# Attention scores in two places of two banks, row scores in three banks, value products in two bursts

**Profiler page.** The page is one execution under the profiler, slowest core; times in us unless marked ns, Lnnn a source line. Parts: engine busy times, 40 slices in busy tenths (PEclk is TensorE's granted clock), DMA queues, the critical chain, the costliest instruction groups (busy, mean ns, idle before and its releaser), DMA issues.

```text
span 1306.7 us, 39328 instructions
## 1 busy us (share of the span) xinstructions
PE 1143.6 (88%) x15183; PEld 761.5 (58%) x15183; DVE 1015.5 (78%) x2186; ACT 789.7 (60%) x1595; POOL 376.0 (29%) x1054
## 2 busy tenths in 40 slices
PE   3488999989999999999999999999988777876775
PEld 3467888864555555555555555555544555655554
DVE  7653645548998989988998898988848887888874
ACT  0031212222888887888888888888846766665774
POOL 1000101011121121211212122121105677775673
PEclk9688999996999999999999999999987988887978
DMA  7246787651322403224042240422301021220100
GB/s 240 62 48 211 202 217 228 199 165 38 71 58 47 88 23 74 62 44 88 22 80 55 49 84 22 84 52 75 84 9 41 19 72 53 59 67 13 50 28 28
DMA packets 83295, 104.94 MB, mean 80 GB/s; under 512 B 18184, under 2 KB 71081, under 8 KB 81035
## 3 DMA queue, kind: packets, MB, share of 16 engines
q1 hardware_dynamic: 83026, 102.39, 30.9%
q0 software_dynamic: 96, 0.20, 0.0%
HBM read 64.03 MB, written 37.81 MB: 78 GB/s over the span
## 4 chain that ended last, share of the span: by engine, by line
PE 63%; DVE 15%; POOL 11%; issue 5%; ACT 4%; DMA 1%; POOLq 0%; DVEq 0%; ACTq 0%
PE psum L1477 20%; PE psum L1448 12%; PE psum L1298 9%; DVE blocks L1070 4%; PE psum L1319 4%; PE psum L1454 3%; PE psum L1409 3%; DVE textmax L1059 2%; POOL sd L769 2%; PE psum L1325 2%; PE psum L1386 2%; POOL dq L801 2%; DVE ks L959 2%; PE psum L1392 2%; POOL root L770 1%
## 5 line engine op out<-in xcount | busy, mean ns | idle before, releaser
L932 ACT ACTIVATE shared<-psum 128x512 f32<-128x512 f32 x960 | 505.8, 583 | 137.4 <-PE psum L1454 112.2
L1070 DVE TENSOR_REDUCE blocks<-psum 128x4 f32<-128x512 f32 (+1 forms) x768 | 423.4, 617 | 51.7 <-PE psum L1409 51.7
L1448 PE MATMUL psum<-qs,ks 51*128 51x512 bf16 (+7 forms) x1728 | 328.0, 280 | 9.6
L1477 PE MATMUL psum<-shared,vs 128*9 128x160 f32 (+8 forms) x6144 | 283.9, 295 | 0.0
L1409 PE MATMUL psum<-ks,qs 51*128 51x512 bf16 (+1 forms) x960 | 223.5, 323 | 7.0 <-DVE textmax L1059 6.6
L1454 PE MATMUL psum<-below,halves 64*128 64x64 bf16 (+3 forms) x1920 | 206.8, 195 | 0.0
L1448 PEld LDWEIGHTS psum<-qs,ks 51*128 51x128 bf16 x1728 | 128.5, 94 | 130.1 <-ACT shared L932 82.6
L1298 PE MATMUL psum<-shared 128*128 128x192 f32 x768 | 138.5, 339 | 40.6 <-DVE shared L979 27.2
L1477 PEld LDWEIGHTS psum<-shared,vs 128*9 128x9 f32 x6144 | 131.1, 90 | 73.2 <-issue 49.7
L1454 PEld LDWEIGHTS psum<-below,halves 64*128 64x128 bf16 x1920 | 149.4, 95 | 26.0 <-issue 0.7
L1298 PEld LDWEIGHTS psum<-shared 128*128 128x128 f32 x768 | 131.7, 200 | 41.9 <-DVE shared L979 27.8
(11 more groups left out here) (158 smaller groups left out, 1922.4 us busy)
## 6 DMA issues: line engine op xcount, KB each, us to landing
shared<-in_xT SPq DMA_DIRECT2D x16, 1536.0 KB, 8.6
context<-av SPq DMA_DIRECT2D x96, 118.1 KB, 1.9
qs<-q_parts SPq DMA_DIRECT2D x96, 99.0 KB
ks<-k_parts SPq DMA_DIRECT2D x96, 99.0 KB
embedded<-shared SPq DMA_DIRECT2D x16, 384.0 KB, 9.1
shared<-embedded SPq DMA_DIRECT2D x8, 768.0 KB, 5.3
q_parts<-shared SPq DMA_DIRECT2D x16, 288.0 KB, 2.7
k_parts<-shared SPq DMA_DIRECT2D x16, 288.0 KB, 3.6
```

Of the source, the lines that this page charges most:

```text
L932: nc.scalar.activation(w32[:, n * BANK:n * BANK + CHUNK_W[n]], s2P[(seq * NS2 + n) % RING3][:, 0:CHUNK_W[n]], ACT.Exp).then_inc(exp_done, 1)
L1070: nc.vector.tensor_reduce(blocks[:, x, at:at + many], by_block[:, 0:many], AX_X, ALU.max, negate=True).then_inc(s1_read, 1)
L1448: last = mm(place[:, at:at + w], kk[:, keys], q[:, P * j + a:P * j + a + w], start=True, stop=True, skip_group_check=True)
L1477: last = mm(place, value, mine, start=j == (NT if c == 0 else NT - 1), stop=True, skip_group_check=True)
```

**Timings so far.**

| | before |
|---|---|
| median of 3 runs | 1312.03 us (1305.69 to 1312.18) |
| profiled execution | 1308.51 us |
| its span | 1306.7 us |
| TensorE busy | 1143.6 us (88%) |
| VectorE busy | 1015.5 us (78%) |
| ScalarE busy | 789.7 us (60%) |
| GpSimd busy | 376.0 us (29%) |
| attention stage, first to last transposed score | 319.0 to 990.9 us |

**Reference program.**

```python
# B = 8, H = 12 heads of width 8, S = 1056
scores = jnp.einsum('bhqd,bhkd->bhqk', qh, kh) / jnp.sqrt(jnp.float32(HD))
causal = jnp.tril(jnp.ones((s, s), dtype=scores.dtype))
scores = scores * causal + -10000.0 * (1.0 - causal)
weights = jax.nn.softmax(scores, axis=-1)
ctx = jnp.einsum('bhqk,bhkd->bhqd', weights, vh)
```

**Modification.** A place of the transposed scores is two banks wide (1024 columns) and there are two of them; one exponential covers a place, five to a head in place of ten. The row scores have three banks in place of four, and two banks of them go with one place. The value products of a head stand in two bursts. The text banks stand behind the first place. In the last three heads the filler products, the sums and the projections are placed anew, and the stage behind has its PSUM banks in another order.

```diff
 BANK = 512
-NS2 = -(-PCOLS // BANK)
+PLACE = 2 * BANK
+NS2 = -(-PCOLS // PLACE)
...
-AV_AFTER = {5: (8, 7, 6, 5, 4), 8: (3, 2)}
-BEHIND_AFTER = {1: (1, 0)}
+AV_AFTER = {4: (8, 7, 6, 5, 4, 3)}
+BEHIND_AFTER = {1: (2, 1, 0)}
...
-BANKS = ((DIAG, 0), (DIAG, 1), *((kind, big) for big in PAIRS for kind in (FOUR, REST)), None)
-TEXT_AFTER = 1
+BANKS = ((DIAG, 0), (DIAG, 1), *((kind, big) for big in PAIRS for kind in (FOUR, REST)))
+TEXT_AFTER = 0
...
-S1_RING = 4
+S1_RING = 3
+S2_RING = 2
...
-        s2P = [psum[:, 4 + i, :] for i in range(RING3)]
+        s2P = [psum[:, 3 + 2 * i:5 + 2 * i, :].rearrange("p a c -> p (a c)") for i in range(S2_RING)]
...
-        downP = psum[:, 3, 0:D]
-        upP = psum[:, 4:6, 0:UPW]
-        x2TP = psum[:, 6:8, 0:UPW]
+        downP = psum[:, 7, 0:D]
+        upP = psum[:, 3:5, 0:UPW]
+        x2TP = psum[:, 5:7, 0:UPW]
...
-                    nc.scalar.activation(w32[:, n * BANK:n * BANK + CHUNK_W[n]], s2P[(seq * NS2 + n) % RING3][:, 0:CHUNK_W[n]],
+                    nc.scalar.activation(w32[:, n * PLACE:n * PLACE + CHUNK_W[n]], s2P[(seq * NS2 + n) % S2_RING][:, 0:CHUNK_W[n]],
...
             def row_scores(u, n):
...
+                for kind, which in BANKS[2 * n:2 * n + 2]:
...
-                if at_all >= RING3:
-                    pe.wait_ge(exp_done, at_all - RING3 + 1)
+                if at_all >= S2_RING:
+                    pe.wait_ge(exp_done, at_all - S2_RING + 1)
...
             def keep_busy(seq, n):
...
                 pe.wait_ge(s1_read, len(USES))
-                mm(psum[:, 0 if half else 3, :], qs[rows, 1 - k, m, 0:P], ks[rows, 1 - k, m, 0:BANK], start=True, stop=True, skip_group_check=True)
+                pe.wait_ge(unread_done, (seq - TAIL) * NS2 - 1 if seq > TAIL else 0)
+                mm(psum[:, 0, :], qs[rows, 1 - k, m, 0:P], ks[rows, 1 - k, m, 0:BANK], start=True, stop=True,
+                   skip_group_check=True).then_inc(unread_done, 1)
                 yield BANK
```

More of the change, by code:

```diff
@@ L78 @@
 BANK = 512
-NS2 = -(-PCOLS // BANK)
+PLACE = 2 * BANK
+NS2 = -(-PCOLS // PLACE)
 def pieces(n):
     out = []
[L85 to L88, removed]
+    for at in range(n * PLACE, n * PLACE + PLACE, BANK):
+        for j in KEYS_ORDER:
+            lo, hi = max(POFF[j], at), min(POFF[j] + S - P * j, at + BANK)
+            if lo < hi:
+                out.append((j, lo - POFF[j], hi - lo, lo - n * PLACE))
     return out
 CHUNKS = [pieces(n) for n in range(NS2)]
-CHUNK_W = [min(BANK, PCOLS - n * BANK) for n in range(NS2)]
-DONE_AT = {j: (POFF[j] + S - P * j - 1) // BANK for j in KEYS_ORDER}
-DIAG_AT = {j: (POFF[j] + min(P, S - P * j) - 1) // BANK for j in KEYS_ORDER}
+CHUNK_W = [min(PLACE, PCOLS - n * PLACE) for n in range(NS2)]
+DONE_AT = {j: (POFF[j] + S - P * j - 1) // PLACE for j in KEYS_ORDER}
 NTH_KEYS = {j: KEYS_ORDER.index(j) for j in KEYS_ORDER}
@@ L108 @@
 NBLK = NT * NT
-BANKS = ((DIAG, 0), (DIAG, 1), *((kind, big) for big in PAIRS for kind in (FOUR, REST)), None)
-TEXT_AFTER = 1
+BANKS = ((DIAG, 0), (DIAG, 1), *((kind, big) for big in PAIRS for kind in (FOUR, REST)))
+TEXT_AFTER = 0
 def uses_of(u):
-    banks = [(u, x) for x in BANKS if x]
+    banks = [(u, x) for x in BANKS]
     if u % TEAM == 0:
-        banks[TEXT_AFTER + 1:TEXT_AFTER + 1] = [(u, (TEXT, 0)), (u, (TEXT, 1)), (u, (TEXT_TEXT, 0))]
+        banks[2 * TEXT_AFTER + 2:2 * TEXT_AFTER + 2] = [(u, (TEXT, 0)), (u, (TEXT, 1)), (u, (TEXT_TEXT, 0))]
     return banks
@@ L384, in early_fusion_kernel @@
         text_stored = sem("text_stored")
-        waits_met = sem("waits_met")
+        waits_met, unread_done = sem("waits_met"), sem("unread_done")
         block = ctx.enter_context(nc.Block())
@@ L435, in early_fusion_kernel @@
         s1P = [psum[:, i, :] for i in range(S1_RING)]
-        s2P = [psum[:, 4 + i, :] for i in range(RING3)]
+        s2P = [psum[:, 3 + 2 * i:5 + 2 * i, :].rearrange("p a c -> p (a c)") for i in range(S2_RING)]
         avP = psum[:, 7, 0:QW]
-        rowsP = [s2P[i][0:3 * NTT, BANK - P:BANK] for i in range(RING3)]
+        rowsP = [s2P[i][0:3 * NTT, PLACE - P:PLACE] for i in range(S2_RING)]
         x1TP = psum[0:DH, 0, 0:CGRP * P].bitcast(F16).rearrange("p (a t) -> p a t", a=2)
@@ L852, in rows_copied @@
                         act.wait_ge(text_in[was // TEAM % RING2], 32 * (was // TEAM // RING2 + 1))
-                nc.scalar.copy(mrows[:, u % ROW_RING], rowsP[carrier(u) % RING3]).then_inc(rows_out, 1)
+                nc.scalar.copy(mrows[:, u % ROW_RING], rowsP[carrier(u) % S2_RING]).then_inc(rows_out, 1)
             def av_out(seq):
@@ L937, in _ @@
                         rows_copied(seq + LEAD - 1)
-                    if seq == HEADS - 1 and n == 7:
+                    if seq == HEADS - 1 and n == 3:
                         token_integers(0)
@@ L1043, in best_of_blocks @@
                 x = u % RING2
-                dve.wait_ge(s1_read, NTH[u, BANKS[-2]] + 1)
+                dve.wait_ge(s1_read, NTH[u, BANKS[-1]] + 1)
                 if u >= RING2:
@@ L1415, in row_scores @@
             def row_scores(u, n):
[L1417 to L1420, removed]
+                if u % H == 0 and n == 0:
+                    pe.wait_ge(qkv_loaded[u // H % RING2], LOADED[u // H])
+                for kind, which in BANKS[2 * n:2 * n + 2]:
                     if kind == DIAG:
@@ L1427, in maxima_as_rows @@
                 pe.wait_ge(parts_ready, u + 1)
-                mm(rowsP[carrier(u) % RING3], nmparts[:, u % RING2], ident[:], start=True, stop=True, skip_group_check=True).then_inc(rows_done, 1)
+                mm(rowsP[carrier(u) % S2_RING], nmparts[:, u % RING2], ident[:], start=True, stop=True, skip_group_check=True).then_inc(rows_done, 1)
             def scores(seq, n):
@@ L1434, in scores @@
                 at_all = seq * NS2 + n
-                place = s2P[at_all % RING3]
-                if at_all >= RING3:
-                    pe.wait_ge(exp_done, at_all - RING3 + 1)
-                if at_all - RING3 in CARRIED:
-                    pe.wait_ge(rows_out, CARRIED[at_all - RING3] + 1)
+                place = s2P[at_all % S2_RING]
+                if at_all >= S2_RING:
+                    pe.wait_ge(exp_done, at_all - S2_RING + 1)
+                if at_all - S2_RING in CARRIED:
+                    pe.wait_ge(rows_out, CARRIED[at_all - S2_RING] + 1)
                 if at_all in CARRIED:
@@ L1559, in hidden_across @@
                     pe.wait_ge(x2T_copied, n)
-                else:
-                    pe.wait_ge(av_read, HEADS)
                 for f in range(FT):
@@ L1572, in down @@
                     pe.wait_ge(weights_step, W2_STEPS)
+                    pe.wait_ge(av_read, HEADS)
                 mm(downP, minus[:], w2s[:], start=True, stop=False)
@@ L1628, in in_the_tail @@
                 if seq == TAIL:
-                    if n == 1:
+                    if n == 0:
                         sum_weights()
[L1631 to L1642, removed]
+                    else:
+                        spread_sums(0, n - 1)
+                if seq == TAIL + 1:
+                    if n < CGRP:
+                        project(n)
+                    if n >= CGRP - 1:
+                        spread_sums(1, n - CGRP + 1)
+                if seq == HEADS - 1:
+                    if n == 0:
+                        spread_sums(1, QT - 1)
+                        project_text(0, RING2)
+                    elif n <= CGRP:
+                        project(CGRP + n - 1)
+                    else:
+                        pe.wait_ge(unread_done, (seq - TAIL) * NS2 + NS2 - 1)
+                        tokens_across(0)
             for u in range(LEAD):
```

**Outcome.** The edit cost 7.4% of the run time.

| | before | after |
|---|---|---|
| median | 1312.11 us (4 runs, 1305.69 to 1312.72) | 1406.86 us (4 runs, 1403.62 to 1411.95) |
| ratio | | 1.0738, 95% interval 1.069 to 1.0785 |
| span of the profiled execution | 1306.7 us | 1403.9 us |
| first to last transposed score | 319.0 to 990.9 us | 320.0 to 1088.5 us |
| TensorE / VectorE / ScalarE busy | 1143.6 / 1015.5 / 789.7 us | 1193.6 / 1017.3 / 749.0 us |

The account below looks back on a forecast made before the run. VectorE was taken to set the attention stage's pace: idle 0.9 us a head in place of 0.55, less 0.15, times 96 some 18 us, less 2 to 4 us; 1312 + 15 = 1327 us, range 1290 to 1358.

Parts of the forecast that it names:

- small credits: Attention stage: 0.15 us a head less idle time, for the earlier text banks and the lighter turn.
- 0.2 us times 96: Attention stage: net loss a head over 96 heads, given as some 18 us.
- VectorE sets the pace and idles behind the bursts: Attention stage: VectorE sets the pace, so ScalarE's gain is off the path; VectorE idles 0.55 us a head before the change.
- Bursts of 1.3 to 1.45 us: Value products: two longer bursts, 0.95 + 0.43 and 1.08 + 0.43 us less the shared turn, 1.3 to 1.45 us.
- TensorE's waits for ScalarE mostly vanish: Attention stage: the change removes most of TensorE's waits for ScalarE's evictions, 0.85 us a head, much already under value products.
- 0.4 to 0.6 us from the end of a burst to the first new bank; VectorE idles 0.45 us at each: Behind each of two bursts: about 1.3 + 0.5 - 1.35 = 0.45 us idle, 0.9 us a head in place of 0.55.
- The stock falls from four banks to three: Row scores feeding VectorE through bursts: 2.2 us falls to 1.65, about 1.35 us left once the last bank is written.
- The formula: VectorE's idle time at a burst: burst plus time to the first new bank, less stock left; 1.3 + 0.5 - 1.35 us.
- 0.15 us a head back for the earlier text banks and the lighter turn: Attention stage: 0.15 us a head off for earlier text banks and one turn fewer between score and value products.
- The tail and the stage behind give 2 to 4 us back: The three tail heads and the stage behind attention: 2 to 4 us won back.

**Why the prediction had the sign right and the size wrong.**

The main cause of the measured 95 us (1312.1 to 1406.9 us) is that the value products of a head stand in two long bursts in place of three short ones; this costs some 60 us. The wide places, two of 1024 columns in place of four of 512, cost about 25 us more. With narrow places and three banks of row scores throughout, going from three bursts to two took the kernel from 1319.8 to 1381.9 us, ratios 1.0090 and 1.0526; with the same bursts and banks, wide places in place of narrow ones took it on to 1406.9 us. Three banks and narrow places with the three short bursts cost only the 0.9% up to 1319.8 us, which in the trace lies mostly in the last heads. In the kernel before, two bursts alone took it to 1382.4 us. The two parts are not independent: with the wide places kept, three short bursts took 1446.5 us, as the value products then had to wait for the wide exponentials.

While a burst runs TensorE makes no scores, and the two engines that live on scores run dry: VectorE, which reduces the row scores, and ScalarE, which takes the exponentials. The bursts themselves take no longer in all: of 240 us in the middle of the stage TensorE was busy with value products for 105.0 us in the kernel before and 86.5 us after, 2.93 and 2.81 us a head. What grew is the time for the scores between them: 3.8 us a head before, 3.9 with three banks, narrow places and three bursts, 4.7 with the same and two bursts, 5.0 after. Between bursts TensorE now meets full banks, although their reader runs dry in every head. These are its weight loads of the row scores with three bursts (first line) and with two (second), both with narrow places and three banks (busy us, mean ns, idle before, releaser):

```profile
L1411 PEld LDWEIGHTS psum<-ks,qs 51*128 51x128 bf16 x350 | 26.8, 93 | 17.0 <-DVE blocks L1072 9.6 <-DVE textmax L1061 7.4
L1411 PEld LDWEIGHTS psum<-ks,qs 51*128 51x128 bf16 x319 | 25.6, 93 | 34.4 <-DVE blocks L1072 21.1 <-DVE blocks L1066 6.6 <-DVE textmax L1061 5.2
```

VectorE idles 1.74 us a head after and 0.67 us before, and the difference times 96 is 103 us; the attention stage grew by 96.6 us. VectorE has the same work in every run, so its idle time must grow with the head: the table tells where the time lies, and the changes from row to row tell what brought it there.

| kernel | ratio | VectorE idle, us a head |
|---|---|---|
| before | 1 | 0.67 |
| three banks, four narrow places, three bursts | 1.0090 | 0.68 |
| two bursts in the kernel before, one bank earlier | 1.0347 | 1.09 |
| two bursts in the kernel before | 1.0524 | 1.47 |
| three banks, four narrow places, two bursts | 1.0526 | 1.39 |
| after, text banks behind the burst | 1.0729 | 1.73 |
| after | 1.0738 | 1.74 |
| after, with three bursts | 1.1021 | 2.00 |

The prediction was 1327 us, 15 us more, with slower by over 0.5% at 0.54. It was reckoned from VectorE's idle time: 0.9 us a head behind the bursts in place of 0.55, less small credits, times 96. (0.2 us times 96 is 19 us and not 18; that changes nothing.) TensorE and the other engines over the same 240 us, the kernel before and after (window, its length, busy us with counts of TensorE, weight loads, VectorE, ScalarE and GpSimd, then TensorE's granted clock):

```profile
600.00:840.00 240.00, 233.88 (x4582) 137.61 (x4581) 216.47 (x428) 197.92 (x428) 47.59 (x253) 1.00 0.28 58
600.00:840.00 240.00, 217.93 (x3951) 123.77 (x3951) 186.66 (x367) 156.95 (x216) 39.80 (x212) 0.99 0.24 51
```

Point by point:

- *VectorE sets the pace and idles behind the bursts.* Half right. It does idle behind the bursts (0.96 and 0.48 us after). But it did not set the pace of the kernel before: there TensorE was busy for 233.9 of the 240 us, and its weight loads waited 4.3 us for VectorE and 30.5 us for ScalarE. In the kernel after TensorE has gaps as well, 22 us, and the weight loads of its scores waited 37 us for VectorE and 42 us for ScalarE: no one engine sets the pace, they hold each other up by turns.
- *Bursts of 1.3 to 1.45 us.* Right: 1.27 us with a few value products just ahead of it, and 1.46 us.
- *TensorE's waits for ScalarE mostly vanish.* Wrong. Weight loads of the transposed scores still waited 23.8 us in 30.75 heads, and a new wait stands ahead of the last place of a head: 17.6 us for the weight loads and, over much the same time, 11.8 us for the product itself. With the weight loads alone that is 1.35 us a head, where it was 0.85. A place of two banks is free only when its whole exponential has ended, and that takes 1.03 us. Handing the same four banks over one by one gave 25 us back, 1406.9 to 1381.9 us (ratios 1.0738 and 1.0526, intervals apart). The Trainium skill, Perfetto Trace Analysis, Optimizing Scalar/DVE Operations, says that where ScalarE and VectorE aren't saturated but cause bubbles on other engines, breaking up instructions may let work be done sooner. This case agrees: ScalarE was busy for 157 of the 240 us, and breaking up its exponentials gave the 25 us back.
- *0.4 to 0.6 us from the end of a burst to the first new bank; VectorE idles 0.45 us at each.* This is the step that failed most. At the second burst it held (the new bank came after 0.43 us, idle time 0.48 us). At the first it did not: VectorE idled 0.96 us. The bank there is the diagonal one, with four products of 128 columns and masks of 512 and 256 more, between the columns of the transposed scores, and came 0.88 us after TensorE's turn. And VectorE had only 1.16 us of work left when the burst began (719.01 to 720.17), not 1.35. In the kernel before, the diagonal banks stood behind a plain one and VectorE didn't feel them. With two bursts in the kernel before, moving both one bank earlier, so that a plain bank comes first, gave 23 us back (ratios 1.0524 and 1.0347), though this move also ended a wait of TensorE for exponentials of 13.3 us in 32 heads. Heads with text banks add to it: behind the second burst VectorE idled 1.10 us in them.
- *The stock falls from four banks to three.* The named driver was the wrong one. With three banks and three short bursts VectorE idles 0.68 us a head, as before, and with four banks and two long bursts 1.47 us. The four banks of the kernel before were not full when a burst began: at the burst that starts at 699.76 VectorE had 0.99 us of work left, less than the 1.16 us after with three banks. The formula could have been tried there: a burst of 1.08 us against a stock of nearly four banks, some 1.9 us, leaves no idle time, and the trace has 0.46 us. A ring feeds its reader through a gap only with what it holds when the gap begins. With four banks and two bursts TensorE was held up by the other ring, ScalarE's, and had no time to fill the fourth; with three banks, narrow places and two bursts its weight loads waited more for VectorE (34.4 us for the row scores) than for ScalarE (21.3 us for the transposed ones).
- *0.15 us a head back for the earlier text banks and the lighter turn.* Not found for the text banks: with them behind the burst again the kernel took 1406.0 us, no different. A head with text banks takes 9.11 us, one without 7.19 us. The lighter turn was not measured by itself.
- *The tail and the stage behind give 2 to 4 us back.* Not found: span and attention stage grew by the same, 97.2 and 96.6 us.

In short, the sum had two gaps of 0.45 us where 0.96 + 0.48 us were measured in a plain head and 1.74 us on the average of all heads, 0.55 us to subtract where 0.67 belonged (the text banks' idle time was left out), and credits that did not come. That it had the sign right is in part luck: the fewer banks that it blamed cost next to nothing. What stays open: 45 us of the 69 us of the two bursts alone are put down to their length, but their distance (six and four banks in place of four, three and three) changed with it, and no run parts the two. Nor is it shown how much of the loss goes through VectorE and how much through ScalarE, as both run dry behind the same bursts (1.17 and 1.06 us with two bursts in the kernel before). Why three short bursts with wide places take 1446.5 us is seen only in part: its value products waited 0.5 to 0.7 us at a time for exponentials and for the copy of the last head's sums (19.0 and 15.5 us in 29 times each), and these waits were not taken away by themselves.

**What to carry to other kernels.**

Where one engine feeds two others through rings, work of its own that feeds neither is a gap for both; keep it in pieces shorter than what the rings hold at that moment, not what they could hold, and let an item that is quickly made stand first behind it. An idle time that grows with the kernel is no proof that its engine sets the pace; look at which engine the others wait for. And try a formula for idle time on the kernel before, whose idle times are in the trace, before using it on the change. A wider buffer with fewer handovers can save its reader a fixed cost per instruction, but the writer gets the space back later; here that was a loss of 25 us. Before an idle time behind a long piece is priced, follow in the timeline what the next consumer's first item is made of, since its time to completion adds to the gap.

**What the runs showed of the hardware.**

Exponentials from PSUM took 603 ns for 512 columns in the kernel before and 1027 ns for 1024 after, so 0.83 ns a column and 179 ns fixed. The Trainium skill, ScalarE: Activation LUTs, What ACT_TABLE_LOAD costs, gives 186 ns + 0.833 ns a column for an activation with immediate scale and bias, estimates of 612 and 1039 ns: the traces agree within 2%. In the kernel before seven exponentials of 512 columns in a row took 3.65 us, 0.52 us each; in the kernel after two of 1024 columns in a row took 2.06 us, 1.03 us each. So in a row 1024 columns took 1.04 us as two instructions and 1.03 us as one, and the wide place saved time only where an exponential stood alone: 41 us of ScalarE's busy time over the kernel, none of which reached the end.

TensorE's clock fell in a pause and did not always come back soon. In the kernel before TensorE was idle for 5.17 us near the end of the stage (951.7 to 956.9 us); the granted clock fell to 0.50 in this pause (the lower level, 1.2 GHz) and was back at 1.00 at 964 us, with TensorE busy all the time since the pause. With three banks, narrow places, three bursts and half as many filler products the same pause was 5.15 us long, and the clock stayed at 0.50 for the 48 us up to the last transposed score, though TensorE was busy without a gap from 970 to 990 us. With as few filler products and two bursts the pause was 3.9 us long and the clock was back at 1.00 within 12 us. So what keeps the clock down is not shown; the number of filler products alone is not it.
